# The soft mixture as one block: next batch's logits between the links of a batch's chain

## What was changed

`n2` goes, and its work moves to the head of `soft_mixture`, which becomes one block without loops. Scaling `mu` and loading gamma, beta and scale move to the load stage at the kernel's start. `XN` holds three batches and `L` two; GpSimd's copies of `XN` go. Work is in units of two tiles: A is the logits of a pair, C its mix. Batch 0's A units run first, while VectorE normalises; the A units of batch b + 1 are put between the steps of batch b's chain (six of eight) and among its C units (two). Rows of later batches are normalised between the chain's steps too. The logits are scaled by ScalarE instead of VectorE; maxima are taken over four tiles at a time. The bias b1 is added by VectorE, so that two activations replace sixteen; b2 is added on the way out of PSUM, and `Hp` is 32 columns wide, each pair of experts writing its own 32 rows.

```diff
+        @block.scalar
+        def _(act):
+            act.dma_start(mu[:, :, :], io["mu"].rearrange("(c p) n -> p c n", p=P)).then_inc(mu_loaded, 16)
+            act.dma_start(keep["gam"][:, :], io["gamma"].partition_broadcast(P)).then_inc(rows_loaded, 16)
+            act.dma_start(keep["bet"][:, :], io["beta"].partition_broadcast(P)).then_inc(rows_loaded, 16)
+            act.dma_start(keep["scol"][:, :], io["scale"].partition_broadcast(P)).then_inc(rows_loaded, 16)
+            act.wait_ge(ss_ready, 2)
+            nc.scalar.activation(sq[:, 0, :], ty[:, :], ACT.Sqrt).then_inc(root_ready, 1)
+            act.wait_ge(rows_loaded, 48)
...
+        @block.tensor
+        def _(pe):
+            pe.wait_ge(ss_ready, 1)
+            for c in range(DC):
+                last = nc.tensor.matmul(pSS[:, :], ones[:, :], sq[:, c, :], start=(c == 0), stop=(c == DC - 1))
+            last.then_inc(sumd, 1)
...
         @block.vector
         def _(dve):
+            v = nc.vector
+            v.memset(ones[:, :], 1.0)
+            dve.wait_ge(mu_loaded, 16)
+            v.tensor_tensor(sq[:, :, :], mu[:, :, :], mu[:, :, :], ALU.mult).then_inc(ss_ready, 1)
+            dve.wait_ge(sumd, 1)
+            v.tensor_scalar(ty[:, :], pSS[:, :], 1e-24, None, ALU.max).then_inc(ss_ready, 1)
+            dve.wait_ge(root_ready, 1)
+            v.reciprocal(tz[:, :], sq[:, 0, :])
...
+            v.tensor_tensor(mu[:, :, :], mu[:, :, :], tz[:, :].unsqueeze(1).broadcast_to([P, DC, NS]), ALU.mult)
             dve.wait_ge(x_loaded, 16)
...
+    XN = [mem.sb(f"XN{u}", [P, TPB, D + 2]) for u in range(3)]
+    L = [mem.sb(f"L{u}", [P, TPB, NS]) for u in range(2)]
+    xT = [mem.sb(f"xT{u}", [P, DC, 2 * P]) for u in range(3)]
+    Hs, Hp = mem.sb("Hs", [P, NP, S0]), mem.sb("Hp", [P, NP, 2 * S0])
+    UNITS = [("A", 0, i) for i in range(PB)]
+    AHEAD = 6
+    for b in range(B):
+        if b + 1 < B:
+            UNITS += [("A", b + 1, i) for i in range(AHEAD)]
+        for i in range(PB):
+            if b + 1 < B and AHEAD + i < PB:
+                UNITS.append(("A", b + 1, AHEAD + i))
+            UNITS.append(("C", b, i))
+    NU, LAST_C = len(UNITS), ("C", B - 1, 0)
+    def rest(b):
+        return UNITS[UNITS.index(("A", b + 1, AHEAD)) if b + 1 < B else UNITS.index(("C", b, 0)):UNITS.index(("C", b, PB - 1)) + 1]
+    PARTS = [(b, p, n) for b in range(B) for n in [2 if b == 0 else 4] for p in range(PB // n)]
...
+    EARLY = PB + PB // 2
+    XN_AT = {}
+    for w, (lo, hi) in enumerate(((EARLY, 3 * PB), (3 * PB, 4 * PB))):
+        for g in range(lo, hi):
+            XN_AT.setdefault((w, (g - lo) * 6 // (hi - lo)), []).append(g)
+    PARTS_AT = {(0, 2): [part_of(1, 4)], (0, 5): [part_of(2, 0), part_of(2, 4)], (1, 5): [part_of(3, 0), part_of(3, 4)]}
...
         @block.vector
+            def normalise(g):
+                b, i = g // PB, g % PB
+                for u in range(2):
+                    t, to = b * TPB + 2 * i + u, XN[b % 3][:, 2 * i + u:2 * i + u + 1, 0:D]
+                    v.scalar_tensor_tensor(to, X[:, t:t + 1, :], mean[:, t:t + 1], gam[:, :].unsqueeze(1), ALU.subtract, ALU.mult)
+                dve.drain()
+                for u in range(2):
+                    t, to = b * TPB + 2 * i + u, XN[b % 3][:, 2 * i + u:2 * i + u + 1, 0:D]
+                    last = v.scalar_tensor_tensor(to, to, rstd[:, t:t + 1], bet[:, :].unsqueeze(1), ALU.mult, ALU.add)
+                last.then_inc(xn_ready, 1)
+            def norm(k):
+                b, p, n = PARTS[k]
+                sl = slice(b * TPB + 2 * n * p, b * TPB + 2 * n * (p + 1))
+                dve.wait_ge(squared, b * PB + n * (p + 1))
+                v.tensor_scalar(ss[:, sl], ss[:, sl], 1e-24, None, ALU.max).then_inc(ss_ready, 1)
+                dve.wait_ge(ss_root, k + 1)
+                v.reciprocal(rn[:, sl], root[:, sl])
+                dve.drain()
...
+                v.tensor_scalar(rn[:, sl], rn[:, sl], scol[:, 0:1], None, ALU.mult).then_inc(rn_ready, 1)
+            def maxima(b, q):
+                dve.wait_ge(l_out, b * PB + 2 * q + 2)
+                v.tensor_reduce(cmq[:, q, :], L[b % 2][:, 4 * q:4 * q + 4, :].rearrange("p t n -> p n t"), AX, ALU.max)
+                v.tensor_reduce(nrm[b % 2][:, 4 * q:4 * q + 4], L[b % 2][:, 4 * q:4 * q + 4, :], AX, ALU.max, negate=True)
+                if q == QT - 1:
+                    dve.drain()
+                    v.tensor_reduce(cm[:, :], cmq[:, :, :].rearrange("p q n -> p n q"), AX, ALU.max).then_inc(cm_ready, 1)
+            def add(b, i):
+                t = b * TPB + 2 * i
+                dve.wait_ge(p_done, UNITS.index(("C", b, i)) + 1)
+                v.reciprocal(rr[:, t:t + 2], rs[:, t:t + 2])
+                dve.drain()
+                for u in range(2):
+                    last = v.scalar_tensor_tensor(X[:, t + u:t + u + 1, :], pL[UNITS.index(("C", b, i)) % 2][:, u:u + 1, :], rr[:, t + u:t + u + 1],
+                                                  X[:, t + u:t + u + 1, :], ALU.mult, ALU.add)
+                last.then_inc(x_ready, 1)
+                dve.drain()
+                for u in range(2):
+                    v.bn_stats(st[:, t + u:t + u + 1, :], X[:, t + u:t + u + 1, :])
+            newton_rstd(nc, dve, mean[:, :], rstd[:, :], st[:, :, :], ln, ve_ready, root_ready, 0, 2)
+            for u in range(3):
+                v.memset(XN[u][:, :, D:D + 2], 1.0)
+            v.memset(Hp[:, :, :], 0.0)
+            dve.drain()
+            for p in range(PB // 2):
+                normalise(2 * p)
+                normalise(2 * p + 1)
+                if p:
+                    norm(p - 1)
+            normalise(PB)
+            norm(PB // 2 - 1)
+            maxima(0, 0)
+            for g in range(PB + 1, EARLY):
+                normalise(g)
+            maxima(0, 1)
+            norm(part_of(1, 0))
+            maxima(0, 2)
+            maxima(0, 3)
+            for b in range(B):
+                def between(k):
+                    for g in XN_AT.get((b, k), []):
+                        normalise(g)
+                    for part in PARTS_AT.get((b, k), []):
+                        norm(part)
+                def minus_maximum(q):
+                    if b or q >= 2:
+                        dve.wait_ge(ed_used, b * QT + q - 1)
+                    v.tensor_tensor(Ed[q % 2][:, :, :], L[b % 2][:, q * 4:q * 4 + 4, :],
+                                    mrow[:, :].unsqueeze(1).broadcast_to([P, 4, NS]), ALU.subtract).then_inc(sub_done, 1)
+                dve.wait_ge(cm_turned, b + 1)
+                between(0)
+                minus_maximum(0)
+                minus_maximum(1)
+                between(1)
+                minus_maximum(2)
+                between(2)
+                minus_maximum(3)
+                between(3)
+                dve.wait_ge(ed_used, b * QT + QT)
+                between(4)
+                dve.wait_ge(loads, LOADED)
+                dve.wait_ge(h_done, b + 1)
+                v.tensor_tensor(Hs[:, :, :], pH[:, :, :], b1[:, :].unsqueeze(2).broadcast_to([P, NP, S0]), ALU.add).then_inc(hs_ready, 1)
+                between(5)
+                if b + 1 < B:
+                    maxima(b + 1, 0)
+                    last = v.tensor_tensor(SO[:, h, :], pA[h][:, 0:D], b2[:, h, :], ALU.add)
+                for i in range(PB):
+                    add(b, i)
+                    for q in range(1, QT):
+                        if b + 1 < B and i == max(2 * q + 2 - AHEAD, q - 1):
+                            maxima(b + 1, q)
         @block.scalar
...
+            sc = nc.scalar
+            def square(g):
+                b, i = g // PB, g % PB
+                if g % 2 == 0:
+                    act.drain()
+                act.wait_ge(xn_ready, g + 1)
+                for u in range(2):
+                    t = b * TPB + 2 * i + u
+                    last = sc.activation(junk[:, g % 2 * 2 + u:g % 2 * 2 + u + 1, :], XN[b % 3][:, 2 * i + u:2 * i + u + 1, 0:D], ACT.Square,
+                                         accum_out=ss[:, t:t + 1])
+                last.then_inc(squared, 1)
+            def take_root(k):
+                b, p, n = PARTS[k]
+                sl = slice(b * TPB + 2 * n * p, b * TPB + 2 * n * (p + 1))
+                act.wait_ge(ss_ready, k + 1)
+                sc.activation(root[:, sl], ss[:, sl], ACT.Sqrt).then_inc(ss_root, 1)
+            def turned(n):
+                act.wait_ge(t_done, n + 1)
+                if n >= 3:
+                    act.wait_ge(p_done, n - 2)
+                sc.activation(xT[n % 3][:, :, :], pT[n % 2][:, :, :], ACT.Copy).then_inc(t_out, 1)
+            def scale_logits(n):
+                kind, b, i = UNITS[n]
+                if kind != "A":
+                    return
+                act.wait_ge(p_done, n + 1)
+                act.wait_ge(rn_ready, part_of(b, i) + 1)
+                for u in range(2):
+                    t = b * TPB + 2 * i + u
```

(215 more changed lines are left out.)

178 lines of the change are left out of this document (37 added, 141 removed).

## What the kernel has to compute

```python
xn = _layernorm(x, ln_gamma, ln_beta)
x_unit = _l2norm(xn, axis=-1)
mu_unit = _l2norm(mu, axis=0)
logits = jnp.einsum('bnd,des->bnes', x_unit * scale, mu_unit)
dispatch = softmax(logits, axis=1)                 # over the 2048 rows of a batch
combine = softmax(logits.reshape(B, N, E * S), -1) # over the 256 slots of a row
slot_in = jnp.einsum('bnd,bnes->besd', xn, dispatch)
h = gelu(jnp.einsum('besd,edh->besh', slot_in, w1) + b1)
slot_out = jnp.einsum('besh,ehd->besd', h, w2) + b2
out = jnp.einsum('besd,bnes->bnd', slot_out, combine)
x = x + out
```

## Where the time went without the edit

| what | us |
|---|---|
| median of three runs | 2990.23 |
| the profiled execution's own time | 2983.06 |
| its span in the trace | 2980.5 |
| `n2` and `sm`, from 710 to the last write of `all_stats` at 1164 | 454 |

### One profiled run, no edit

One profiled execution on the slowest core, in us unless ns is written; L12 is line 12 of the kernel. 1 busy time (PEld: TensorE's weight loads), 2 busy tenths in 40 slices (PEclk: granted clock), 3 DMA queues, 4 the chain that ended last, 5 costly groups with the idle time before them and its releaser, 6 DMA issues. The chain is left out here.

```text
span 2980.5 us, 66135 instructions
## 1 busy us (share of the span) xinstructions
PE 2462.1 (83%) x24678; PEld 1401.8 (47%) x24682; DVE 1611.3 (54%) x2639; ACT 1784.7 (60%) x2718; POOL 752.3 (25%) x1058
## 2 busy tenths in 40 slices
PE   5888897984277785995599999999999997788992
PEld 3555554552255563663333333333333335666772
DVE  4767668586834453774564445544455533860223
ACT  2443535352433233452599999999999993355641
POOL 1203020110100000784211112221122110457356
PEclk9999999996688887997799999999999998889996
DMA  6810000001000001447366655676556623568787
GB/s 203 273 51 2 1 1 1 1 1 36 0 1 0 0 0 18 123 148 148 95 123 122 121 100 105 130 130 115 105 99 131 122 46 110 171 213 293 265 277 262
DMA packets 263831, 308.73 MB, mean 104 GB/s; under 512 B 112640, under 2 KB 192016, under 8 KB 263440
## 3 DMA queue, kind: packets, MB, share of 16 engines
q1 hardware_dynamic: 251280, 271.48, 37.1%
q0 software_dynamic: 12288, 33.57, 3.2%
HBM read 157.37 MB, written 147.59 MB: 102 GB/s over the span
## 5 line engine op out<-in xcount | busy, mean ns | idle before, releaser
L1672 ACT ACTIVATE at_PT<-at_pS 128x1024 f32<-128x1024 f32 (+2 forms) x1152 | 1001.9, 1266 | 7.3 <-PE at_pS L1699 7.2
L1530 POOL TENSOR_SCALAR_AFFINE_SELECT at_PT<-at_PT 128x256 f32<-128x256 f32 (+1 forms) x384 | 196.2, 520 | 819.6 <-ACT at_PT L1672 819.1
L1699 PE MATMUL at_pS<-hd_QT,hd_KT 99*32 99x512 bf16 (+3 forms) x5120 | 317.2, 350 | 6.7 <-issue 5.2
L1699 PE MATMUL at_pS<-at_QT,at_KT 99*32 99x512 bf16 (+3 forms) x5120 | 314.5, 348 | 2.5 <-issue 1.0
L1620 DVE COPY at_OT<-at_pO 128x512 f32<-128x512 f32 x64 | 44.3, 692 | 475.8 <-PE at_pO L1717 471.2
L1717 PE MATMUL at_pO<-at_PT,hd_V 128*32 128x512 f32 (+3 forms) x2560 | 286.8, 528 | 0.1
L1717 PE MATMUL at_pO<-at_PT,at_V 128*32 128x512 f32 (+3 forms) x2560 | 285.3, 528 | 0.3 <-POOL at_PT L1530 0.3
L2243 PE MATMUL tl_bank<-tl_W,tl_xT 128*128 x896 | 225.6, 391 | 15.7 <-issue 14.7
L1699 PEld LDWEIGHTS at_pS<-hd_QT,hd_KT 99*32 99x32 bf16 x5120 | 110.9, 95 | 266.1 <-ACT at_PT L1672 175.1
L1699 PEld LDWEIGHTS at_pS<-at_QT,at_KT 99*32 99x32 bf16 x5120 | 109.7, 95 | 263.0 <-ACT at_PT L1672 175.0
L482 ACT ACTIVATE la_ft<-la_ft 128x1024 f32<-128x1024 f32 x128 | 135.2, 1056 | 162.3 <-DVE la_ft L335 162.1
(11 more groups left out here) (331 smaller groups left out, 4150.0 us busy)
## 6 DMA issues: line engine op xcount, KB each, us to landing
tl_xin<-rows_in SPq DMA_DIRECT2D x56, 512.0 KB, 5.8
rows_out<-tl_yout SPq DMA_DIRECT2D x56, 512.0 KB, 3.8
score_terms<-at_parts SPq DMA_DIRECT2D x60, 384.0 KB, 5.1
rows_in<-la_zeros SPq DMA_DIRECT2D x8, 2048.0 KB, 8.0
rotated_qk<-qk_qkT SPq DMA_DIRECT2D x16, 1024.0 KB, 4.3
at_qk<-rotated_qk SPq DMA_DIRECT2D x60, 256.0 KB, 4.2
rows_in<-la_zeros SPq DMA_DIRECT2D x4, 3072.0 KB, 11.1
values<-qk_rv SPq DMA_DIRECT2D x64, 192.0 KB, 4.6
```

What stands on the lines that cost most here:

```text
L1530: nc.gpsimd.affine_select(out=d, in_=d, compare_op=ALU.is_ge, fill=0.0, base=0, pattern=of, channel_multiplier=-1).then_inc(masked, 1)
L1672: nc.scalar.activation(PT[u % 6][:, 0:banks, 0:width], pS[u % 3][:, 0:banks, 0:width], ACT.Exp, scale=HD ** -0.5).then_inc(exp_done, 1)
L1699: last = mm(pS[u % 3][r:r + 32, b, col:col + 512 - off], KT[par][0:KS, h, kb * P + r:kb * P + r + 32], QT[par][0:KS, h, c * 512 + off:(c + ...
```

## Measured

Run time went down by 3.4%.

The kernel takes 2888.98 us, median of 8 runs (2886.77 to 2890.28), against 2989.89 us (8 runs): 100.9 us less, ratio 0.966 (95% interval 0.965 to 0.9671). The profiled execution's span is 2887.5 us.

The account below looks back on a forecast made before the run. The prediction took TensorE to bound the soft mixture: 51 + 216 + 58 = 325 us against 454, 129 less; after 3 us for the load stage and 2 for stalls, 124 us saved, 2866 us, range 2842 to 2898.

Parts of the forecast that it names:

- Three batches at 72 us: Soft mixture, batches with another one behind them: 72 us each with TensorE as the bound, 216 us for the three.
- 64 us of work: TensorE's work per such batch: mix 21.1 us, next logits 20.0, collecting slots 16.2, the chain's second part about 7.
- 8 us uncovered: Part of each batch's chain, about 8 us, left uncovered because some waits on VectorE and ScalarE outlast one unit.
- Work under work: Soft mixture: the change moves work to run beneath other work instead of one engine after another, so TensorE becomes the bound.
- The last batch, 58 us: Final batch, no logits to fill in: 69.8 us less the row maxima and most of sixteen small activations, 58 us.
- The head, 51 us: Until the first chain: statistics and fills 10 us, a quarter of normalising 14.6, four roots 8, last logits and maxima 18.
- The load stage, 3 us: Kernel's start: grows by about 3 us because scaling mu now stands before the row statistics on VectorE.
- The strongest way to end slower: In-order engines: eighteen inserted units cost the chains 92 us, normalising between links 34; kernel 3006 us; chance of slower 0.03.

## Looking back

### Why the time came out above the forecast, inside its range

The main cause of the measured gain, as far as runs have shown it, is the experts' new step inside each batch's chain, 40.5 of 100.9 us, and not the overlap that gives the change its name. By place, about 55 us of the gain lie ahead of the first chain and about 50 in the four batches, less some 5 to 7 us at the kernel's start. The new step is one addition, two activations, products 32 columns wide and b2 added on the way out of PSUM, in place of sixteen activations, products 128 columns wide and two more for b2. Put alone into the kernel before, it takes the time from 2990.3 to 2949.8 us, and three batches then take 245.5 us, where the kernel before takes 276.7 and the whole change 241.1. So as built these batches gained hardly more than the shorter chain alone brings: what the rest of the change brings there, the rows moved beside the chain take back (without them three batches take 196.6 us). Taken out of the kernel after, with b2 still added on the way out, the step costs only 18.4 us: the last two chains grow by 7.5 and 9.1 us, the first two by 2.0 and 1.3, because something else sets those.

That something else, the rows, is where most of the missing 23 us went. The forecast was 2866 us and the time 2889 us. Point by point:

- **Three batches at 72 us, TensorE the bound with 64 us of work and 8 us uncovered.** This step failed. They took 93.5, 83.1 and 64.5 us, 241 in place of 216. The sum held TensorE's work and put the rows (normalising, squares and roots of 20 pairs of tiles) at nothing beside it. They aren't free: the engines take their work in order, so a row operation ahead of a link delays it. With the rows left out of the links the kernel took 2848.1 us, 41 us less, and the three batches 67, 65 and 65 us. The third batch, which has no rows in its links, beat the forecast, and TensorE is not the bound there either: it is busy for 53.4 of the 64.5 us by its records, so the 64 us of work was too much and the 8 us uncovered too little. Before, 40 of 64 tiles in the normalising stage cost about 40/64 of 58.6, 36.6 us, so as built their move beside the chain brings nothing.
- **How the rows delay it.** A good part is VectorE waiting at a row norm for ScalarE's root, with the next step of the chain queued behind it: in batch 1 an addition whose operand was ready at 910.2 us started at 918.2 us. With four of the five roots moved into the mix and the fifth one step on, the links of the first two batches were 21 us shorter, against 43 us with no rows at all, and the kernel took 2877.0 us, 12 us less. The Trainium skill, "Perfetto Trace Analysis", section "Tensor Engine Instruction (MATMUL, LD_WEIGHTS)", says that ScalarE and VectorE run what is queued strictly first in, first out; the trace agrees, with those 8 us.
- **Work under work: the next batch's logits, in units of two tiles, fill the links (the steps of the chain).** As built their place there is worth nothing: with all units moved from the links to the mix the kernel took 2888.0 us against 2889.0. The idea isn't wrong: with the rows left out as well, units in the links are worth 20.9 us (2869.0 against 2848.1). Units and rows compete for the same gaps and the same in-order queues.
- **The last batch, 58 us.** It took 50.2 us. The sum left the mix at 24.9 us, and in units of two tiles it took 19.5; of the chain it left about 33 us, which took 30.7. It had taken off the row maxima and most of the small activations, but not what narrow products bring, 1.07 us where wide ones took 3.72 us.
- **The head, 51 us.** It took 57. The sum counted a quarter of the normalising, the 16 tiles of batch 0, but eight tiles of batch 1 are normalised ahead of the first chain too, 7.0 us at 1.75 us a pair. VectorE also waited 1.8 and 2.4 us for ScalarE's squares at two of the row norms, and the column maxima of four tiles take 1.9 us each.
- **The load stage, 3 us.** Scaling mu cost more: the row statistics behind it on VectorE start at 14.6 us in place of 9.3, when x has long been there. The soft mixture starts 6.7 us later; the rest of that is not explained, and in the traces of other kernels with the same load stage the soft mixture starts anywhere from 716 to 723 us.
- **The strongest way to end slower: each inserted unit delays the chain by about 5 us, and the normalising between the links costs 34.** The second half came: the rows between the links cost 41 us. The first did not: in the third batch, without rows, six units make the links 3.0 us longer than the last batch's (33.7 against 30.7 us), and where rows stand too, taking six units out made the links 16.0 and 12.5 us shorter but the mixes 9.5 and 8.8 us longer.

So the direction and the range held, by errors that partly cancel: three batches and the head came out 31 us longer than the sum had them, and the last batch 8 us shorter, because the rows beside the chain were put at nothing and eight tiles of the head were not counted, while the shorter chain and mix were taken for less than they are. That the time fell inside the range is in part luck. What the rest of the gain divides into (mixing in pairs, the row maxima leaving the chain, batch 0's logits beside the normalising, logits beside the mix) was not tried apart. By the traces about 37 of the 55 us ahead of the first chain are the 40 tiles' normalising that the first two chains then pay for; the other 18 us were not tried by a run.

### What to carry to other kernels

Before filling the gaps of a dependent chain with other work, shorten the chain: here sixteen tiny activations, wide products of mostly zeros and two products for a bias cost 10.9 us of a batch's chain. What is put between links should itself wait for nothing: an operation that waits for another engine, ahead of a link in an in-order queue, holds up all that stands behind it, so such steps go where the engine has slack. And the busiest engine's sum is only a lower bound for an overlapped stage: in the first batch TensorE was busy for 69.7 of 93.5 us, VectorE for 59.4 and ScalarE for 47.7, so none was full. The time was set by the order in which steps of the chain and other work stood in the queues, and that order has to be followed step by step.

### What the runs showed of the hardware

- Eight products in sixteen instructions, with 32 columns of weights and each written to rows of its own, four groups in turn, took 1.07 us against 3.72 us with 128 columns, 3.5 times less, at a granted clock of 1.00 both times. The Trainium skill, "TensorEngine Tiling (Array Packing)", section "Theoretical Speedup", gives up to four times for 32; the trace agrees, with 3.5.
- A maximum over 128 x 1024 values took 1.91 us where it reads with a stride of 256 values, and 1.21 us where it reads them in a row (16 of each in the kernel after). The first also writes 256 values to each partition and the second four, so what the stride alone costs is not separated.
- One root between two exponentials cost two table loads of 1.28 us each on ScalarE (batch 0, at 796.0 and 797.6 us); the two roots behind a batch's GELU shared one more load (at 910.6 us in batch 1). The Trainium skill, "ScalarE: Activation LUTs", section "Table sets: the hidden batching unit", says to batch functions by their set, at some 2.7 us a load; the rule fits here, and for the price the measured 1.28 us decides: the root of batch 1 starts at 911.85 us, 1.3 us after the load began.
